# Self-attention scores on two halves of TensorE's rows, each query tile as one unit

## The chip, the cores and the metric

The program runs on one core of a Trainium2 chip. Its engines are TensorE (PE), VectorE (DVE), ScalarE (ACT), GpSimd (POOL) and SyncE (SP); each works through its own list of instructions, and semaphores tie the lists together. The metric is the device time of one execution in microseconds, as the median of several runs.

## The reference

One decoder layer on x of 4 batches x 256 tokens x 256 channels: self-attention, cross-attention over 1601 context tokens, and a mixture of 64 experts; after each a residual and a layer norm. Only the self-attention matters here. It has 32 query heads of 64 channels, 8 key/value heads (4 query heads share one), a causal window of 128 keys and a sink term per head:

```python
logits = jnp.einsum('bqhmd,bkhd->bhmqk', q, k) * SM_SCALE
mask = (j > i) | (j <= i - SLIDING_WINDOW)
logits = jnp.where(mask, -jnp.inf, logits)
m = jnp.max(logits, axis=-1, keepdims=True)
e = jnp.exp(logits - m)
w = e / (jnp.sum(e, axis=-1, keepdims=True) + jnp.exp(s - m))
out = jnp.einsum('bhmqk,bkhd->bqhmd', w, v).reshape(Bv, Tv, N_HEADS * HEAD_DIM)
```

## The kernel before

Self-attention, cross-attention and experts run one after the other. `self_attention` loops over 4 batches. Nothing sets the order but the code: each engine's instructions run as written, and a wait holds up everything behind it on that engine.

A batch has three stages. In the first, PE projects q, k and v for two query tiles of 128 tokens, DVE and POOL apply the rotary factors, PE transposes the results into one of three PSUM banks (`turn`, L240), and ACT copies them to `qT` and `kT` (L500, L504). In `qT` two heads of 64 channels lie one above the other on the 128 partitions. In `kT` the keys of one key head stand twice: rows 0 to 63 in slot 0 and rows 64 to 127 in slot 1, and the other halves are zero (memsets at L330, L331). So one product with 128 rows yields the scores of two heads side by side, half of its rows multiplied by zero.

The second stage goes through 8 groups, one for each key head. A group has three units of one PSUM bank each: unit 0 is query tile 0 (4 heads x 128 keys), units 1 and 2 are query tile 1 (2 heads x 256 keys each). For a unit, `scores` (L265) writes the mask into the bank with a bf16 product of 512 columns (L273) and adds the f32 products (L277). An f32 product appears in the trace as two records. DVE reduces the bank to its maxima (`maxima`, L384) and negates them (L388); ACT takes the exponentials and sums from the bank (`exponentials`, L521), which frees it. DVE forms denominator and reciprocal (`denominators`, L397, L402), POOL multiplies (L472), PE transposes the probabilities in three fills of a `turn` bank (`turn_probs`, L288), DVE copies the fills (`copy_probs`, L410), and for every two groups PE multiplies them with v (`weigh_values`, L299), two key heads in two column halves of 64; ACT copies the result (L533).

The orders are staggered. PE runs scores(0), scores(1), and then for each g: scores(g+2), weigh_values for even g from 2 on, turn_probs(g). DVE runs for each g: maxima(g), denominators(g-1), copy_probs(g-2). `claim_turn` (L219) makes a fill wait until the fill three before it has been copied.

The third stage is the output projection (L320) with residual and norm.

## Time and profile before

| what | us |
|---|---|
| median of 3 runs | 1402.22 (1402.14 to 1406.92) |
| the profiled execution | 1408.18 |
| its span, first to last instruction | 1406.4 |
| PE busy | 1231.0 (88%) |
| DVE busy | 956.7 (68%) |
| ACT busy | 653.3 (46%) |
| POOL busy | 436.2 (31%) |

Busy times are sums over the whole span; the stages have different limits, so a stage has to be read by itself. PE's records overlap, as matmuls are pipelined: the spacing of starts tells what one costs, not its length. PEld is PE's loading of weights. The mean granted clock of TensorE was 0.944 of full speed, and it takes two values only, 1.00 (2.4 GHz) and 0.50 (1.2 GHz). A timeline row merges successive instructions of one line; "x12" says how many, and the bracket tells how long the engine was idle before and what ended it.

### The profile page before, as it was taken

The numbers are of one execution on the slowest core, as the hardware profiler recorded it, in microseconds if no ns is written. First come the engines' busy times: TensorE is split into PE (matmuls) and PEld (weight loads), VectorE is DVE, ScalarE is ACT, GpSimd is POOL, SyncE is SP. The second block draws the span as 40 slices with busy tenths as digits, with TensorE's granted clock in tenths as the row PEclk, the third lists the DMA queues.
The fourth block names the chain that finished last, engine by engine and source line by source line (L and its number), as shares of the span: only waits on it lengthen the run. The fifth ranks groups of instructions, "written<-read, shape, count | busy, mean of one in ns | idle before, by whom it ended". The sixth has DMA issues, their size and how long they took to land. (4 is left out here: it accounts for less than half of the span.)

```text
span 1406.4 us, 24468 instructions
## 1 busy us (share of the span) xinstructions
PE 1231.0 (88%) x7660; PEld 778.1 (55%) x7660; DVE 956.7 (68%) x1904; ACT 653.3 (46%) x1553; POOL 436.2 (31%) x526
## 2 busy tenths in 40 slices
PE   7889899898897598989799879999897699999996
PEld 3445455455455473456445654466343588888884
DVE  6765774774782487868675968767782567767776
ACT  2541450550460275668366846666565233333331
POOL 4444443452551370025100620044000034343432
PEclk9899899899898699999899999999998699999999
DMA  8000000000000001000100010000000333233320
GB/s 308 16 1 0 15 0 0 15 0 0 0 0 24 20 2 48 2 2 2 49 1 2 2 49 2 1 1 1 1 2 0 107 103 125 105 105 109 121 98 30
DMA packets 19531, 51.65 MB, mean 37 GB/s; under 512 B 3629, under 2 KB 7597, under 8 KB 19311
## 3 DMA queue, kind: packets, MB, share of 16 engines
q1 hardware_dynamic: 15965, 39.49, 8.2%
q10 hardware_dynamic: 3474, 11.00, 2.1%
q8 instruction: 50, 0.82, 0.3%
q14 instruction: 42, 0.34, 0.1%
HBM read 49.16 MB, written 1.32 MB: 36 GB/s over the span
## 5 line engine op out<-in xcount | busy, mean ns | idle before, releaser
L1422 ACT ACTIVATE probs<-xscore 128x512 f32<-128x512 f32 (+1 forms) x416 | 225.2, 593 | 117.9 <-PE xscore L895 115.9
L1145 DVE TENSOR_REDUCE mx_part<-wide 128x1 f32<-128x448 f32 x352 | 198.1, 619 | 22.2 <-PE wide L862 21.3
L1609 PE MATMUL gate_up<-h_parts,w_parts 128*128 128x512 f32 x792 | 195.8, 397 | 3.8 <-DVE w_parts L1659 3.8
L1609 PEld LDWEIGHTS gate_up<-h_parts,w_parts 128*128 128x128 f32 x792 | 151.6, 192 | 38.3 <-issue 4.2
L1766 POOL TENSOR_TENSOR act_w<-prod,mix_w 128x512 f32<-128x512 f32 x66 | 107.3, 1626 | 191.9 <-DVE prod L1718 162.8
L895 PE MATMUL xscore<-qTx,kTx 128*128 128x256 bf16 (+1 forms) x832 | 138.0, 283 | 23.8 <-DVE qTx L1170 13.5
L915 PE MATMUL outs<-probs,v 128*32 128x256 f32 (+2 forms) x1792 | 144.4, 397 | 0.1
L521 ACT ACTIVATE probs<-score,negm 128x128 f32<-128x128 f32 (+1 forms) x256 | 103.7, 427 | 61.8 <-DVE negm L388 61.8
L472 POOL TENSOR_TENSOR probs<-probs,rden 128x512 f32<-128x512 f32 x64 | 92.5, 1466 | 127.8 <-DVE rden L402 127.8
L895 PEld LDWEIGHTS xscore<-qTx,kTx 128*128 128x128 bf16 (+1 forms) x832 | 63.7, 100 | 121.9 <-ACT probs L1422 81.5
L1802 ACT ACTIVATE th<-gate_up 128x512 f32<-128x512 f32 x66 | 39.5, 598 | 173.7 <-PE gate_up L1609 173.7
L862 PE MATMUL wide<-kTx,qT 128*128 128x448 bf16 (+1 forms) x448 | 107.6, 341 | 2.3 <-ACT v L1412 1.9
L1621 PE MATMUL y_sum<-act_parts,w_parts 128*128 128x512 f32 x396 | 104.2, 399 | 5.0 <-ACT act_parts L1814 2.6
L277 PE MATMUL score<-kT,qT 128*128 128x256 f32 (+1 forms) x256 | 106.8, 522 | 0.0
L254 PE MATMUL proj<-w_qkv,xT 128*128 128x512 f32 x192 | 91.8, 612 | 10.5 <-DMA b_qkv<-in_qkv_b 9.0
L457 POOL TENSOR_TENSOR y_sin<-hT,sin 128x256 f32<-128x256 f32 x80 | 91.0, 1159 | 31.7 <-DVE hT L360 31.7
L1715 DVE SCALAR_TENSOR_TENSOR gated<-th,gate_up 128x512 f32<-128x512 f32 x66 | 45.5, 689 | 76.2 <-ACT th L1802 76.1
L384 DVE TENSOR_REDUCE mx<-score 128x2 f32<-128x512 f32 (+1 forms) x96 | 66.1, 688 | 37.2 <-PE score L277 36.4
L1621 PEld LDWEIGHTS y_sum<-act_parts,w_parts 128*128 128x128 f32 x396 | 74.5, 189 | 23.6 <-ACT act_parts L1814 4.5
L762 PE MATMUL wide<-w_kv,ctxT 128*128 128x256 f32 (+1 forms) x272 | 75.0, 402 | 5.9 <-DVEq L1023 5.9
L410 DVE COPY probsT<-turn 128x512 f32<-128x512 f32 x96 | 59.8, 683 | 25.7 <-PE turn L288 25.7
L915 PEld LDWEIGHTS outs<-probs,v 128*32 128x32 f32 (+2 forms) x1792 | 35.4, 108 | 67.2 <-issue 35.2
(179 smaller groups left out, 2030.6 us busy)
## 6 DMA issues: line engine op xcount, KB each, us to landing
mix_w<-mix_rows SPq DMA_DIRECT2D x33, 512.0 KB, 3.9
weights<-in_pairs SPq DMA_DIRECT2D x33, 384.0 KB, 4.1
ctxT<-in_ctxT SPq DMA_DIRECT2D x3, 1601.0 KB, 6.8
w_qkv<-in_qkv_wT ACTq DMA_DIRECT2D x3, 1024.0 KB, 9.9
w_out<-in_out_wT ACTq DMA_DIRECT2D x1, 2048.0 KB, 20.3
ctxT<-in_ctxT ACTq DMA_DIRECT2D x1, 1601.0 KB, 21.9
b_qkv<-in_qkv_b ACTq DMA_DIRECT2D x3, 512.0 KB, 10.9
xT<-in_xT SPq DMA_DIRECT2D x4, 256.0 KB, 2.8
```

The costliest lines, as they stand in the source:

```text
L254: mm = nc.tensor.matmul(proj[j % 2][:, :], xT[:, k, q * P:(q + 1) * P], w_qkv[:, k, c * CHUNK:(c + 1) * CHUNK], start=(k == 0), stop=(k == ...
L277: mm = nc.tensor.matmul(score[u][:, e * 2 * w:(e + 1) * 2 * w], qT[:, g * Q_MULT // 2 + pair, q * P:(q + 1) * P], kT[:, g, :, 0:w], start= ...
L472: op = nc.gpsimd.tensor_tensor(p, p, rden[:, g % 3, q, :].unsqueeze(2).broadcast_to([P, Q_MULT, hi - lo]), ALU.mult)
L521: op = nc.scalar.activation(probs[:, g % 3, m, q * P:q * P + w], score[u][:, e * w:(e + 1) * w], ACT.Exp, bias=negm[:, g % 3, q, m:m + 1], ...
L862: nc.tensor.matmul(max_bank(g, i)[:, 0:cols], qT0[:, h, q * P:(q + 1) * P], kT[:, h, lo:lo + cols], start=True, stop=True).then_inc(wide_d ...
L895: mm = nc.tensor.matmul(score[pair][0:n, e * T:(e + 1) * T], kT[:, g * GH + j, t * P:t * P + n], qT[:, g % 2, j, :], start=True, stop=True)
L915: mm = nc.tensor.matmul(outs[32 * j:32 * j + V_COLS, side_, :], v1[0:rows, v_tile, g * GH + j, :], probs[0:rows, (slot + j // 2) % 6, j % ...
L1145: nc.vector.tensor_reduce(mx_part[:, q, e, c - 1:c] if c else mx[:, q, e, 0:1], max_bank(g, i)[:, 0:cols], AX_X, ALU.max).then_inc(mx_read ...
L1422: nc.scalar.activation(probs[0:n, m % 6, :, :].rearrange("p e t -> p (e t)"), score[pair][0:n, :], ACT.Exp).then_inc(exp_done, 1)
L1609: mm = nc.tensor.matmul(gate_up[:, c, s, :], w_parts[:, slot, w, lo:lo + P], h_parts[:, h, k, c * HALF:(c + 1) * HALF], start=(i == 0), st ...
L1621: mm = nc.tensor.matmul(y[:, c, d, :], w_parts[:, slot, w, GU + d * P:GU + (d + 1) * P], act_parts[:, c, a, :], start=(first and i == 0), ...
L1766: nc.gpsimd.tensor_tensor(act_w[:, c, :], prod[:, c, :], mix_w[:, slot, c * HALF:(c + 1) * HALF], ALU.mult)\
```

## The change

The PSUM banks are dealt out anew: `score` takes four banks (query tile x side) in place of three, and `turn` two in place of three. The scores of a query tile are now one unit. Its mask is written into the two banks of the tile, one product for each side. Then come four f32 products of 64 rows each, head 0 of the pair on rows 0 to 63 into side 0, head 1 on rows 64 to 127 into side 1. `kT` loses its second slot and its zeros, and one copy fills it. DVE reduces a tile with one instruction over two banks, and the semaphores count 16 units instead of 24 a batch. `claim_turn` waits for the fill two before.

```diff
-                    for u in range(G_UNITS):
-                        n = g * G_UNITS + u
-                        pe.wait_ge(exp_done, at(b, N_UNITS, max(n - 2, 0)))
-                        heads = range(4) if u == 0 else range(2 * u - 2, 2 * u)
-                        q, w = (0, P) if u == 0 else (1, 2 * P)
-                        m = masks_bf[:, 0:P] if u == 0 else masks_bf[:, P:KEYS]
-                        nc.tensor.matmul(score[u][:, :], ident_bf[:, :],
-                                         m.unsqueeze(1).broadcast_to([P, len(heads), w]), start=True, stop=False)
-                        pairs = range(heads[0] // 2, (heads[-1] + 1) // 2)
-                        for e, pair in enumerate(pairs):
-                            mm = nc.tensor.matmul(score[u][:, e * 2 * w:(e + 1) * 2 * w],
-                                                  qT[:, g * Q_MULT // 2 + pair, q * P:(q + 1) * P],
-                                                  kT[:, g, :, 0:w], start=False, stop=(pair == pairs[-1]))
+                    for q in range(QT):
+                        pe.wait_ge(exp_done, at(b, N_SCORES, max(g * QT + q - 1, 0)))
+                        w = (q + 1) * P
+                        m = masks_bf[:, 0:P] if q == 0 else masks_bf[:, P:KEYS]
+                        for side in range(2):
+                            nc.tensor.matmul(score[:, q, side, 0:2 * w], ident_bf[:, :],
+                                             m.unsqueeze(1).broadcast_to([P, 2, w]), start=True, stop=False)
+                        for e in range(2):
+                            for side in range(2):
+                                r = slice(side * DH, (side + 1) * DH)
+                                mm = nc.tensor.matmul(score[:, q, side, e * w:(e + 1) * w],
+                                                      qT[r, g * Q_MULT // 2 + e, q * P:(q + 1) * P],
+                                                      kT[r, g, 0:w], start=False, stop=(e == 1))
                         mm.then_inc(score_done, 1)
...
-                    if f < 3:
-                        pe.wait_ge(probs_copied, at(b, N_UNITS, 0))
-                    elif f < T_FILLS + 3:
-                        pe.wait_ge(turn_copied, at(b, T_FILLS, f - 2))
+                    if f < N_TURN:
+                        pe.wait_ge(probs_copied, at(b, N_FILLS, 0))
+                    elif f < T_FILLS + N_TURN:
+                        pe.wait_ge(turn_copied, at(b, T_FILLS, f - N_TURN + 1))
                     else:
-                        pe.wait_ge(probs_copied, at(b, N_UNITS, f - T_FILLS - 2))
+                        pe.wait_ge(probs_copied, at(b, N_FILLS, f - T_FILLS - N_TURN + 1))
...
+                    for q in range(QT):
+                        n, w = g * QT + q, (q + 1) * P
+                        dve.wait_ge(score_done, at(b, N_SCORES, n + 1))
+                        nc.vector.tensor_reduce(mx[:, g % 3, q, :].rearrange("p (e s) -> p s e", s=2),
+                                                score[:, q, :, 0:2 * w].rearrange("p s (e k) -> p s e k", e=2), AX_X, ALU.max)\
...
-                            for s in range(2):
-                                rows, lo = slice(s * DH, (s + 1) * DH), 4 * (c - Q_CHUNKS)
-                                op = nc.scalar.activation(kT[rows, lo:lo + 4, s, q * P:(q + 1) * P], src[rows], ACT.Copy)
+                            lo = 4 * (c - Q_CHUNKS)
+                            op = nc.scalar.activation(kT[:, lo:lo + 4, q * P:(q + 1) * P], src, ACT.Copy)
```

On PE, the scores of one group stood in a row before like this (a number behind `score` is the unit's bank, the brackets name the semaphores waited for):

```order
L273 MATMUL score0<-masks_bf,ident_bf1 128x512 [waits exp_done]
L277 MATMUL score0<-kT,qT 128x256 x2
L269 REGISTER_ALU
L273 MATMUL score1<-masks_bf,ident_bf1 128x512 [waits exp_done]
L277 MATMUL score1<-kT,qT 128x512
L269 REGISTER_ALU
L273 MATMUL score2<-masks_bf,ident_bf1 128x512 [waits exp_done]
L277 MATMUL score2<-kT,qT 128x512
```

and now like this, with masks and products of both tiles:

```order
L274 MATMUL score<-masks_bf,ident_bf1 128x256 [waits exp_done]
L274 MATMUL score<-masks_bf,ident_bf1 128x256
L279 MATMUL score<-kT,qT 128x128 x4
L270 REGISTER_ALU
L274 MATMUL score<-masks_bf,ident_bf1 128x512 [waits exp_done]
L274 MATMUL score<-masks_bf,ident_bf1 128x512
L279 MATMUL score<-kT,qT 128x256 x4
```

There are two waits instead of three, and each is followed by work for both banks of a tile; masks (128 rows) and products (64 rows) alternate as before.

Behind them on PE, the three fills of turn_probs of group 1 went through three banks before:

```order
L288 MATMUL turn0<-ident,probs 128x128 [waits probs_copied,normed]
L288 MATMUL turn0<-ident,probs 128x128 x3
L288 MATMUL turn1<-ident,probs 128x128 [waits probs_copied]
L288 MATMUL turn1<-ident,probs 128x128 x3
L288 MATMUL turn2<-ident,probs 128x128 [waits probs_copied]
L288 MATMUL turn2<-ident,probs 128x128 x3
```

and go through two now:

```order
L228 REGISTER_ALU [waits normed]
L290 MATMUL turn1<-ident,probs 128x128 [waits probs_copied]
L290 MATMUL turn1<-ident,probs 128x128 x3
L228 REGISTER_ALU
L290 MATMUL turn0<-ident,probs 128x128 [waits probs_copied]
L290 MATMUL turn0<-ident,probs 128x128 x3
L228 REGISTER_ALU
L290 MATMUL turn1<-ident,probs 128x128 [waits probs_copied]
L290 MATMUL turn1<-ident,probs 128x128 x3
```

The third fill, into turn1, has the same bank as the first of the group and so needs that one's copy.

On DVE, one pass of the staggered loop from the maxima to the reciprocal, before:

```order
L384 TENSOR_REDUCE mx<-score 128x4
L388 TENSOR_SCALAR negm<-mx 128x4
L382 REGISTER_ALU
L384 TENSOR_REDUCE mx<-score 128x2
L388 TENSOR_SCALAR negm<-mx 128x2
L382 REGISTER_ALU
L384 TENSOR_REDUCE mx<-score 128x2
L388 TENSOR_SCALAR negm<-mx 128x2
L391 TENSOR_TENSOR sink_arg<-negm,sinks 128x8
L396 REGISTER_ALU
L397 TENSOR_TENSOR den<-sums,sink_exp 128x8
L402 RECIPROCAL rden<-den 128x8
```

and now:

```order
L382 TENSOR_REDUCE mx<-score 128x2x2
L386 TENSOR_SCALAR negm<-mx 128x4
L381 REGISTER_ALU
L382 TENSOR_REDUCE mx<-score 128x2x2
L386 TENSOR_SCALAR negm<-mx 128x4
L389 TENSOR_TENSOR sink_arg<-negm,sinks 128x8
L394 REGISTER_ALU
L395 TENSOR_TENSOR den<-sums,sink_exp 128x8
L400 RECIPROCAL rden<-den 128x8
```

The copies still follow this row, so they stand behind the maxima of the group two further on and behind a denominator; one reduction and one negation are gone.

## Rows read from the trace of the kernel before

**Rows 1.** Windows of batches 0 and 1; start:end, length, busy us (instructions) by engine, clock
```profile
47.00:105.80 58.80, 53.13 (x233) 29.32 (x233) 41.42 (x96) 31.78 (x144) 23.12 (x16) 0.93 0.00 1
105.80:120.30 14.50, 14.02 (x64) 12.01 (x64) 0.87 (x3) 0.00 (x0) 0.00 (x0) 1.00 0.00 0
120.30:155.00 34.70, 28.56 (x96) 14.07 (x96) 29.28 (x39) 8.80 (x15) 24.67 (x22) 0.94 0.05 15
```

**Rows 2.** Waits of PE from 47 to 105.8 us; total, times, longest
```profile
PE proj L299 <- DVE probsT L410: 3.2, 2, 2.1
```

**Rows 3.** Windows, two stretches in the middle of batch 0
```profile
62.00:74.00 12.00, 12.00 (x60) 6.87 (x58) 10.39 (x25) 7.83 (x40) 7.47 (x6) 1.00 0.01 2
74.00:86.00 12.00, 12.00 (x61) 7.04 (x60) 9.96 (x25) 7.71 (x37) 5.67 (x5) 1.00 0.00 1
```

**Rows 4.** Timeline of PE, 56 to 82 us; start, length, instructions
```profile
58.78 1.02 PE L277 MATMUL score<-kT,qT 128*128 128x512 f32 x2
...
69.00 1.02 PE L277 MATMUL score<-kT,qT 128*128 128x512 f32 x2
69.95 2.79 PE L299 MATMUL proj<-probsT,v 128*64 128x512 f32 x12
72.67 1.53 PE L288 MATMUL turn<-ident,probs 128*128 128x128 f32 x12
74.04 0.38 PE L273 MATMUL score<-masks_bf,ident_bf 128*128 128x512 bf16 x1
...
77.27 1.47 PE L288 MATMUL turn<-ident,probs 128*128 128x128 f32 x12
78.58 0.38 PE L273 MATMUL score<-masks_bf,ident_bf 128*128 128x512 bf16 x1
```

**Rows 5.** Timeline of PE and of ACT, start of the stage
```profile
43.37 1.97 PE L240 MATMUL turn<-ident,k_twice 128*128 128x128 f32 x8 [3.38 <-DVE k_twice L350]
46.99 0.61 PE L273 MATMUL score<-masks_bf,ident_bf 128*128 128x512 bf16 x1 [1.65 <-ACT kT L504]
...
44.52 2.41 ACT L504 ACTIVATE kT<-turn 64x512 f32<-64x512 f32 x4 [3.90 <-PE turn L240]
```

**Rows 6.** Timeline of PE and its window, of PEld; weight loads
```profile
1094.40 7.09 PE L1584 MATMUL y_sum<-w_router,hT 128*128 128x65 f32 x32 [4.62 <-DMA w_router<-in_router_wT]
...
1094.40:1101.50 7.10, 7.10 (x33) 7.10 (x34) 0.96 (x1) 0.84 (x1) 0.00 (x0) 0.50 0.31 108
...
70.43 0.14 PEld L299 LDWEIGHTS proj<-probsT,v 128*64 128x64 f32 x2 [0.29 <-issue]
```

**Rows 7.** Groups of DVE by shape, reductions of cross-attention; busy us, mean ns
```profile
L1145 DVE TENSOR_REDUCE mx_part<-wide 128x1 f32<-128x448 f32 x352 | 198.1, 619 | 22.2 <-PE wide L862 21.3
...
L1145 DVE TENSOR_REDUCE mx<-wide 128x1 f32<-128x257 f32 x96 | 36.3, 419 | 46.8 <-PE wide L862 39.0 <-issue 7.8
```

**Rows 8.** Timeline of ACT, four exponentials of 256 columns and the next
```profile
71.60 0.49 ACT L521 ACTIVATE probs<-score,negm 128x256 f32<-128x256 f32 x1
...
73.39 0.24 ACT L526 ACTIVATE sink_exp<-sink_arg 128x8 f32<-128x8 f32 x1
```

**Rows 9.** Timeline of DVE, last reduction of scores(7) and the copies
```profile
89.42 0.69 DVE L384 TENSOR_REDUCE mx<-score 128x2 f32<-128x512 f32 x1 [0.18 <-PE score L277]
...
90.82 1.89 DVE L410 COPY probsT<-turn 128x512 f32<-128x512 f32 x3
```

**Rows 10.** Timeline of PE, behind scores(7)
```profile
89.22 1.47 PE L288 MATMUL turn<-ident,probs 128*128 128x128 f32 x12
92.76 4.49 PE L299 MATMUL proj<-probsT,v 128*64 128x512 f32 x12 [2.07 <-DVE probsT L410]
```

**Rows 11.** Windows, granted clock at both ends of the stage
```profile
47.00:51.89 4.89, 4.89 (x10) 2.86 (x11) 1.28 (x3) 1.50 (x8) 0.00 (x0) 0.50 0.01 2
...
89.44:92.85 3.41, 1.34 (x14) 1.11 (x14) 3.31 (x9) 2.32 (x12) 1.92 (x2) 1.00 0.00 0
92.85:96.26 3.41, 3.41 (x10) 0.95 (x12) 1.20 (x2) 0.00 (x0) 3.07 (x3) 0.50 0.00 0
```

More of the change, by code:

```diff
@@ L142, in self_attention @@
         proj = [psum(f"proj{i}", [P, CHUNK]) for i in range(2)]
-        turn = [psum(f"turn{i}", [P, CHUNK]) for i in range(3)]
-        score = [psum(f"score{i}", [P, CHUNK]) for i in range(G_UNITS)]
+        turn = [psum(f"turn{i}", [P, CHUNK]) for i in range(N_TURN)]
+        score = psum("score", [P, QT, 2, CHUNK])
         consts_in = sem("consts_in")
@@ L287, in turn_probs @@
                         for m in range(Q_MULT):
[L288 removed]
+                            mm = nc.tensor.transpose(turn[f % N_TURN][:, m * P:(m + 1) * P],
                                                      probs[:, g % 3, m, u * P:(u + 1) * P], keep.ident[:, :])
@@ L508, in exponentials @@
                 def exponentials(g):
-                    for u in range(G_UNITS):
-                        n = g * G_UNITS + u
-                        act.wait_ge(negm_ready, at(b, N_UNITS, n + 1))
-                        if u == 0:
+                    for q in range(QT):
+                        n, w = g * QT + q, (q + 1) * P
+                        act.wait_ge(negm_ready, at(b, N_SCORES, n + 1))
+                        if q == 0:
                             if g >= 3:
@@ L516, in exponentials @@
                                 act.wait_ge(den_ready, at(b, N_GROUPS, g - 2))
-                            heads, q, w = range(4), 0, P
-                        else:
-                            heads, q, w = range(2 * u - 2, 2 * u), 1, 2 * P
-                        for e, m in enumerate(heads):
-                            op = nc.scalar.activation(probs[:, g % 3, m, q * P:q * P + w], score[u][:, e * w:(e + 1) * w],
+                        for m in range(Q_MULT):
+                            e, side = m // 2, m % 2
+                            op = nc.scalar.activation(probs[:, g % 3, m, q * P:q * P + w], score[:, q, side, e * w:(e + 1) * w],
                                                       ACT.Exp, bias=negm[:, g % 3, q, m:m + 1], scale=SM_SCALE,
```

34 lines of the change are left out of this document (13 added, 21 removed).

## The prediction

> **What bounds the kernel now.** I first cut the span into stages [rows 1]. The four batches of self-attention fill some 450 us; one batch is 35 us of projection and turning, 59 us of scoring, turning of probabilities and weighting, and an output projection of 14.5 us. Only the 59 us stage and its start are touched, so four times 59 us, 17% of the span, is what the change can act on. The rest of the span shares no line with it. Next, what PE waits for in that stage: it is idle for 5.7 of 58.8 us [rows 1], 3.2 of them for DVE's copies [rows 2] and most of the others at the start. In the middle of the stage [rows 3] PE is busy in every microsecond of two 12 us stretches (12.00 of 12.00) and DVE for 10 of 12, ACT (overlap of its records included) for under 8. So PE sets the pace, but DVE is only some 2 us in 12 behind it. That is the first thing to see: whatever PE is given back beyond that goes nowhere.
>
> How a pair of groups runs is in the PE timeline [rows 4]. The three score units of a group go from 74.04 to 77.27: 3.23 us, three times a mask of 0.215 and 0.86 of f32 products. Then 12 transposes take 1.31 (77.27 to 78.58), and next come the scores of the following group, ending (78.58 + 3.23) at 81.81: 4.54 us for a group without weigh_values. One with it, 69.86 to 77.27, takes 7.41. The pair is 11.95.
>
> **What is removed.** One, two half-height copies of kT become one. ACT's four take 2.41 us and PE starts its scores when they end, at 46.99 [rows 5]. After: the first copy starts at 44.52 and lasts 0.60; the last needs the transposes that end at 45.34, so it ends near 45.96 and PE starts near 46.03. Gain 0.95 us a batch, on the path. The two zeroing memsets stand at the program's start, where every engine waits for the first loads; I take 0.
>
> Two, PE's products. Before, a product of 64 real rows runs over 128 rows with half of kT zero. Now there are four products of 128 and four of 256 columns instead of two of 256 and two of 512, with each neighbouring pair in different row halves. The trace has no row tiles, but weigh_values puts two f32 products in two column halves: 12 records of 512 columns take 2.72 us (69.95 to 72.67 [rows 4]), where 12 serial ones at 0.43 would need 5.16. So a pair costs what one does. If that holds for rows, products cost 4 x 0.107 + 4 x 0.213 = 1.28, half of 2.58; masks have the same columns as before, 0.64. PE: 1.92 instead of 3.23 a group. If it does not hold, nothing is saved.
>
> **What is added.** One, changes of form. Into the 64-column form: products end at 69.00 + 2 x 0.43 = 69.86, the next starts at 69.95, and the first of six pairs is longer (2.72 is 6 x 0.43, plus 0.15 of which 0.1 is the way out). So 0.15 in. Out: 0.1, and 0.06 in the transposes (12 take 1.37, against 1.31 without a change). The weights loaded behind a change are uncovered; for row tiles they are 128 columns wide, not 64, which I put at 0.05 more, as much again as is seen for 64: 0.20 in, 0.11 out to a bf16 mask, 0.15 out to a transpose. A group has 2 x 0.20 + 0.11 = 0.51 inside its scores, so 2.43 us, and 0.15 behind them; where weigh_values follows, that change exists already. Bounds: 0, if the array changes for free, and twice these, since no row of this form exists. I take the middle because both directions of the one change that is traced agree.
>
> Here stands a rule of the Trainium skill: "TensorE: Matmul & The Clock Gate", LDWEIGHTS, says loading time goes by columns and not by rows. It bears on this change, as 16 loads replace 8. By that rule, with loads one at a time, the first query tile would cost 8 x 0.11 rather than 0.43: 14 us over 32 groups, 1433. The 0.11 is from the trace: 32 f32 products of only 65 columns take 7.10 us, 0.222 each, at a clock of 0.50 [rows 6]. But the loads of a column pair run side by side (two records in 0.14 [rows 6]), so neither the sum nor a chance rests on it.
>
> Two, fewer and larger units on DVE. Reduction of 448 columns takes 619 ns, of 257 columns 419 [rows 7]: 1.05 ns a column, so 512 more add 0.54. A unit of query tile 1 is 0.72 + 0.54 = 1.25 us until its negation. DVE's sum falls by some 0.28 a group (one start-up and one negation less), but now nothing of tile 1 can be reduced until all its four products are done, and the four exponentials behind it (4 x 0.45 [rows 8]) release the bank as one.
>
> Three, which decides, two turn banks in place of three. The third fill of a group now needs DVE's copy of the first one of the same group, and DVE copies only after the maxima of group g+2 and the denominators of g+1. From the end S of the scores: 0.20 until DVE starts (scores(7) end at 89.22, [rows 9, 10]), 1.40 from the start of a reduction to the first copy (89.42 to 90.82 [rows 9], with negation, sum, denominator and reciprocal between), and 0.54 for the longer reduction: first copy at S + 2.14, done 0.68 later, PE goes on at S + 2.87 and ends the fill (0.44) at S + 3.31. PE by itself needs 0.15 + 1.31. Before, a third bank let PE go on and DVE's work was hidden behind the next scores. So:
> - group without weigh_values: 3.31 + 2.43 = 5.74, against 4.54.
> - group with it: PE is 2.72 in weigh_values, the first fill ends at S + 3.31, copy and hand-over take it to S + 4.25, third fill S + 4.69, with scores 7.12, against 7.41.
>
> **The sum, one batch.** Start: scores of groups 0 to 2 end at 58.78 + 0.86 = 59.64 now. After: 46.03, plus 2.43 at half clock, as there now [rows 11] (4.87) = 50.9; then twice the chain of query tile 1, scores, reduction 1.25 + 0.45 of lags, exponentials 1.79 + 0.1, next scores 1.59 (0.53 + 1.06), i.e. 3.6 + 1.59 each: 61.2. That is +1.6, the 0.95 included. Groups 0 to 4: now 59.64 to 89.22 (start of the transposes behind scores(7) [rows 10]), 29.6; after 3 x 5.74 + 2 x 7.12 = 31.5: +1.9. End: weigh_values waits for DVE's copies already, 2.07 us [rows 10]; the copies come 0.6 to 0.7 later: +0.7. Together +4.2, times four batches: +17 us. On the profiled execution, 1408.2 (span 1406.4 and 1.8 around it), that is 1425; the median shown is 6.0 lower, so I predict 1419.
>
> With free changes of form the chain of the start loses 1.5 to 2 and the groups 2 to 2.5 us a batch, 16 in all: +0 or 1, 1403. Doubled: 16 more, 1435.
>
> The Trainium skill has the same warning in general words: "TensorEngine Tiling (Array Packing)", PSUM Bottleneck, says that tiling makes TensorE faster but not the emptying of PSUM. By that alone the result is no gain, 1402; the rows above add the loss through the third fill.
>
> **Rivals.**
> - The clock. Before weigh_values PE is idle for 2.07 us [rows 10], and from 92.85 to 96.26 the granted clock is 0.50, i.e. 1.2 GHz, though PE is busy again; up to 92.85 it was 1.00, with PE busy for 1.34 of the 3.41 us shown [rows 11]. The changed kernel has such holes: 1.7 us before scores(1) of tile 1, some 2.6 before scores(2), 1.8 in each group without weigh_values. At half clock through the start, two units cost 1.59 more each: +13 us in all, 1432. One more stretch like that of 92.85 to 96.26 in each batch (half of 3.41 lost) makes 1439. Against it: the holes of the groups lie between stretches of dense work like those at 1.00 in [rows 3].
> - Row halves do not overlap. Products stay 2.57 and the changes come on top: 1.28 us x 32 = 41 more, 1460. The column pairs speak against it.
> - No difference: changes of form nearly free, or DVE's chain shorter than I read; 1402, between 1396 and 1409.
> - Faster. PE's own work sets the pace and the third fill does not wait. Then each batch gains 0.95 and 8 x (1.31 - 0.66) = 5.2: 6.2 x 4 = 25 us, 1377. It decides where DVE's first copy is done before the two fills, 1.02 us, are. My chain says 2.8 us; already today the copy starts 1.6 us after the end of the scores (89.22 to 90.82 [rows 9, 10]).
> - The change does not do what it says: then products appear in the trace as 128*128; the operands' 64 rows leave little room for that, and I give it nothing of its own.
>
> **Chances.** Forecast 0.45, clock 0.22, no overlap 0.08, no difference 0.17, faster 0.08. A difference under 0.5% (7 us) can't be told from none. Faster 0.08; within 0.5%: 0.17 and the low edge of the forecast, 0.19; slower 0.73. The range leaves out the no-overlap case and the faster one: 1399 to 1444. The forecast alone, by the bounds of the form changes, is 1408 to 1430.
>
> **What would show it.** kT copies of 128x512, about 0.6, and scores starting 0.95 earlier after the last transposes. Product records of 64*128 in pairs at one start, scores of a group 2.4 us from the first mask to the last product. PE idle before the third fill of groups 0, 1, 3 and 5, released by DVE's copy, 1.8 us each; DVE idle for scores grown. The reduction of tile 1 at 1.23 us. The stage 59 grown to 62 to 63, the projection and output stages the same. I am wrong if PE does not wait at the third fill, if scores take over 3 us a group, or if the stretches of 0.50 become more.

## The result, and the profile after

The changed kernel takes 1428.45 us (median of 4 runs, 1426.16 to 1431.37), the kernel before on the same chip 1402.18. The ratio is 1.0184, with an interval of 1.0151 to 1.0217: slower by about 26 us. The profiled execution took 1431.37 with a span of 1429.5, which is 23.1 more than before. One thing on the kernel before has to be known for what follows: its executions do not all take one time (on one chip six of 18 took 1397 to 1400 us at a mean granted clock of 0.953 to 0.955, the other twelve 1405 to 1408 at 0.945 to 0.948), and the profiled one, 1408.18 at 0.944, is of the longer kind.

First the stages. These are the windows of the changed kernel: the scoring stage of batch 0, its output projection, and the scoring stages of batches 1, 2 and 3. The columns are those of [rows 1]: start and end, length, busy time of PE, PEld, DVE, ACT and POOL, each with its number of instructions, and then the granted clock.

```profile
50.01:115.51 65.50, 50.23 (x305) 27.51 (x305) 38.23 (x80) 32.20 (x144) 23.14 (x16) 0.89 0.00 1
115.51:130.07 14.56, 14.05 (x64) 12.04 (x64) 0.90 (x3) 0.00 (x0) 0.00 (x0) 1.00 0.00 1
163.80:228.33 64.53, 49.90 (x304) 27.37 (x305) 38.30 (x80) 32.20 (x144) 23.14 (x16) 0.90 0.00 0
276.62:344.30 67.68, 53.86 (x305) 29.34 (x305) 38.29 (x80) 32.20 (x144) 23.14 (x16) 0.83 0.00 0
392.50:460.30 67.80, 53.99 (x304) 29.48 (x305) 38.29 (x80) 32.20 (x144) 23.13 (x16) 0.83 0.00 0
```

Read them against [rows 1]. The stage of batch 0 grew from 58.8 to 65.5. PE's busy time went down, from 53.1 to 50.2, and so did DVE's, from 41.4 to 38.2. PE's idle time went up from 5.7 to 15.3. The two batches with the granted clock at 0.83 are 3.2 longer than batch 1. The output projection is the same.

Second, what PE waits for in self-attention as a whole (engine, line, whom it waited for: total, times, longest):

```profile
PE turn L290 <- DVE probsT L408: 30.9, 32, 1.7
PE score L274 <- ACT probs L516: 15.3, 8, 2.5
...
PE proj L301 <- DVE probsT L408: 6.3, 8, 0.8
...
PE turn L242 <- ACT qT L498: 2.4, 1, 2.4
```

The first row is the wait ahead of a fill for a bank of turn: seven third fills a batch, and a second fill (0.2 us) in the last group. The second is the mask of a tile waiting for the exponentials of that tile one group earlier, twice a batch, in the start of the stage. The kernel before had nothing of the first and 1.3 us of the second (0.3 once a batch); there the wait ahead of weigh_values was the largest of the stage [rows 2], and over four batches that one has shrunk from 12.8 to 6.3.

Third, one stretch of PE's timeline, with the two kinds of group:

```profile
67.46 1.17 PE L290 MATMUL turn<-ident,probs 128*128 128x128 f32 x8
70.19 0.66 PE L290 MATMUL turn<-ident,probs 128*128 128x128 f32 x4 [1.56 <-DVE probsT L408]
70.68 0.38 PE L274 MATMUL score<-masks_bf,ident_bf 128*128 128x256 bf16 x2
70.99 0.71 PE L279 MATMUL score<-kT,qT 64*128 64x128 f32 x8
71.64 0.60 PE L274 MATMUL score<-masks_bf,ident_bf 128*128 128x512 bf16 x2
72.17 1.14 PE L279 MATMUL score<-kT,qT 64*128 64x256 f32 x8
73.24 1.09 PE L290 MATMUL turn<-ident,probs 128*128 128x128 f32 x8
75.96 0.66 PE L290 MATMUL turn<-ident,probs 128*128 128x128 f32 x4 [1.63 <-DVE probsT L408]
...
79.01 2.79 PE L301 MATMUL proj<-probsT,v 128*64 128x512 f32 x12
...
83.27 0.66 PE L290 MATMUL turn<-ident,probs 128*128 128x128 f32 x4 [0.45 <-DVE probsT L408]
...
86.33 1.09 PE L290 MATMUL turn<-ident,probs 128*128 128x128 f32 x8
```

From one pair of fills to the next, 67.46 to 73.24 and 73.24 to 79.01, a group without weigh_values takes 5.78; from 79.01 to 86.33, one with it takes 7.32. Before it was 4.54 and 7.41 [rows 4]. The scores themselves take 2.56 (70.68 to 73.24) and no longer 3.23. The 12 transposes, which took 1.31 in one piece, are now two fills, a hole of 1.6, and a third. So the scores got 0.67 faster and the group 1.24 slower.

On DVE, right behind the scores of 67.46, stands the chain that the hole waits for:

```profile
67.58 1.23 DVE L382 TENSOR_REDUCE mx<-score 128x4 f32<-128x1024 f32 x1 [3.42 <-PE score L279]
...
69.14 0.17 DVE L395 TENSOR_TENSOR den<-sums,sink_exp 128x8 f32<-128x8 f32 x1
...
69.46 0.67 DVE L408 COPY probsT<-turn 128x512 f32<-128x512 f32 x1
```

The copy starts 2.00 behind the scores, against 1.60 before (89.22 to 90.82 [rows 9, 10]), and PE goes on at 70.19, which is 2.73 behind them.

Fourth, the start of the stage in batch 0, on PE and the granted clock over it. The first row stands in the projection stage:

```profile
25.38 0.63 PE L242 MATMUL turn<-ident,roped 128*128 128x128 f32 x4 [2.39 <-ACT qT L498]
...
50.01 0.60 PE L274 MATMUL score<-masks_bf,ident_bf 128*128 128x256 bf16 x2 [0.76 <-ACT kT L501]
57.95 1.03 PE L274 MATMUL score<-masks_bf,ident_bf 128*128 128x512 bf16 x2 [2.53 <-ACT probs L516]
64.49 1.03 PE L274 MATMUL score<-masks_bf,ident_bf 128*128 128x512 bf16 x2 [1.81 <-ACT probs L516]
...
50.01:54.00 3.99, 3.99 (x18) 2.35 (x20) 0.86 (x2) 1.26 (x7) 0.00 (x0) 0.50 0.00 0
54.00:57.40 3.40, 1.41 (x14) 0.65 (x12) 2.35 (x5) 1.69 (x9) 0.00 (x0) 1.00 0.01 2
57.40:67.46 10.06, 7.71 (x30) 3.69 (x30) 2.98 (x7) 5.41 (x29) 2.89 (x2) 0.50 0.00 0
...
286.10:299.80 13.70, 11.14 (x50) 6.35 (x48) 7.58 (x17) 5.71 (x29) 5.79 (x4) 0.50 0.00 0
```

The two waits of 2.53 and 1.81 are those for the exponentials. Behind 3.4 us in which PE was busy for 1.41, the clock is at 0.50 (1.2 GHz) for 10 us. In batch 2 such a stretch lasts 13.7 us, 6.7 of them behind the start, in the first groups. The start, from the first mask to the end of scores(2), grew from 12.65 (46.99 to 59.64) to 17.45 (50.01 to 67.46). In batches 1 to 3 it takes 16.5 to 16.6, against 12.9 to 13.1 before.

All four batches, from the first projection product to the first mask, and from there to the output projection:

| | batch 0 | 1 | 2 | 3 |
|---|---|---|---|---|
| projection stage, before | 38.02 | 35.44 | 35.41 | 35.39 |
| after | 40.74 | 33.72 | 33.66 | 33.68 |
| scoring stage, before | 58.78 | 59.00 | 59.13 | 59.20 |
| after | 65.50 | 64.53 | 67.74 | 67.76 |

The scoring stages give +29.4 us, the projection stages -2.5, and at the output projection of batch 3 the changed kernel is 27.3 behind (0.3 of it from the very start). Some 4 of these come back in the rest of the program, which the change does not touch: 1.6 at a wait for the router's weights (4.6 before, 3.0 now), the rest in small pieces whose cause was not followed. The medians differ by 26.

### The profile page after: what moved, and what is told of

Same layout as the page of the kernel before. It is cut to its first block and busy times, and to the rows that moved or that the text cites. A ratio compares the mean times of both kernels' runs of the same rounds, so it can differ in the third digit from the quotient of the medians.

```text
span 1429.5 us, 24926 instructions
## 1 busy us (share of the span) xinstructions
PE 1221.9 (85%) x7948; PEld 771.8 (54%) x7948; DVE 940.3 (66%) x1838; ACT 645.2 (45%) x1537; POOL 436.3 (31%) x526
## 5 line engine op out<-in xcount | busy, mean ns | idle before, releaser
L1604 PEld LDWEIGHTS gate_up<-h_parts,w_parts 128*128 128x128 f32 x792 | 151.8, 192 | 38.2 <-issue 4.0
L382 DVE TENSOR_REDUCE mx<-score 128x4 f32<-128x512 f32 x64 | 61.2, 957 | 70.5 <-PE score L279 70.4
L290 PE MATMUL turn<-ident,probs 128*128 128x128 f32 x384 | 59.1, 292 | 30.9 <-DVE probsT L408 30.9
L408 DVE COPY probsT<-turn 128x512 f32<-128x512 f32 x96 | 62.8, 685 | 29.7 <-PE turn L290 28.9
L279 PE MATMUL score<-kT,qT 64*128 64x256 f32 (+1 forms) x512 | 74.7, 421 | 0.0
```

The source lines that it names most:

```text
L1604: mm = nc.tensor.matmul(gate_up[:, c, s, :], w_parts[:, slot, w, lo:lo + P], h_parts[:, h, k, c * HALF:(c + 1) * HALF], start=(i == 0), st ...
```

## The experiments

The change makes three things at once: turn has two banks, a unit of query tile 1 is coarse (one wait, one reduction, one release for 1024 columns), and products run on row halves. All kernels here compute the whole result. The ratios are to the kernel before on the same chip, in percent with the interval; the stage is that of batches 0 to 3; the waits are PE's over all four batches, ahead of a fill for DVE's copy (first number) and of a mask for exponentials (second). The last column counts the batches, of four, in which the third weigh_values runs at the clock 0.50; there its 12 records take 4.1 to 4.4 us from start to start and not 2.72, so a kernel can gain or lose up to 7 us there beside what its edit does to the waits.

| kernel | turn banks | units | products | against before | scoring stage | waits | at 0.50 |
|---|---|---|---|---|---|---|---|
| before | 3 | fine | 128 rows | | 58.8 59.0 59.1 59.2 | 0, 1.3 | 4 |
| e1 | 2 | fine | 128 rows | +1.6 (1.2 to 2.1) | 64.0 63.3 63.2 63.2 | 24.2, 1.3 | 0 |
| e6 | 3 | coarse | 128 rows | +2.4 (1.9 to 2.9) | 68.4 66.4 68.6 64.0 | 0, 31.2 | 3 |
| e2 | 2 | coarse | 128 rows | +3.9 (3.4 to 4.3) | 73.3 73.1 73.0 72.9 | 34.8, 19.0 | 4 |
| e11 | 3 | coarse | halves, tile 1 | +0.8 (0.5 to 1.1) | 59.9 62.4 62.4 59.9 | 0, 25.8 | 2 |
| e4 | 3 | fine | halves, tile 1 | 0.0 (-0.1 to 0.2) | 57.5 56.6 59.3 59.3 | 0, 13.3 | 2 |
| changed | 2 | coarse | halves | +1.8 (1.5 to 2.2) | 65.5 64.5 67.7 67.8 | 30.9, 15.3 | 2 |

**Two turn banks alone (e1).** The kernel before with two banks of turn (N_TURN is 2) and nothing else:

```diff
-        turn = [psum(f"turn{i}", [P, CHUNK]) for i in range(3)]
+        turn = [psum(f"turn{i}", [P, CHUNK]) for i in range(N_TURN)]
...
-                        pe.wait_ge(probs_copied, at(b, N_UNITS, f - T_FILLS - 2))
+                        pe.wait_ge(probs_copied, at(b, N_UNITS, f - T_FILLS - N_TURN + 1))
```

> The kernel before with one edit: two turn banks in place of three (the eighth PSUM bank stays unused). Theory (the third fill of a group waits for DVE's copy of the first): a group without weigh_values goes from 4.54 to 6.0 us (first copy 1.60 us after the scores end at the earliest, 0.73 until PE goes on, 0.44 fill, 3.23 scores), one with it from 7.41 to 7.9; with 2.4 us of waiting for ACT's first copies in batch 0 that is 4 to 4.5 us a batch, about 1421. Rival (changes of array form and the coarser units make the loss): 1402, no more than 3 us off.

Measured: 1426.39 us (1423.62 to 1432.18), ratio 1.0162 (1.0120 to 1.0205), about +23, 5 us above what I expected. In PE's timeline of this kernel a third fill stands behind its hole, in a group without weigh_values:

```profile
87.34 0.66 PE L289 MATMUL turn<-ident,probs 128*128 128x128 f32 x4 [1.59 <-DVE probsT L411]
```

The holes are 0.8 to 1.6 in such groups and 0.4 in the others, much as in the changed kernel. So the third fill's wait does not need row halves or coarse units; it comes from the bank that was taken away.

**All but the row halves (e2).** The changed kernel with kT in two slots with zeros, and products of 128 rows:

```diff
-                                r = slice(side * DH, (side + 1) * DH)
                                 mm = nc.tensor.matmul(score[:, q, side, e * w:(e + 1) * w],
-                                                      qT[r, g * Q_MULT // 2 + e, q * P:(q + 1) * P],
-                                                      kT[r, g, 0:w], start=False, stop=(e == 1))
+                                                      qT[:, g * Q_MULT // 2 + e, q * P:(q + 1) * P],
+                                                      kT[:, g, side, 0:w], start=False, stop=(e == 1))
```

> The changed kernel with its banks, units and waits, but kT with zeros in two slots and products over 128 rows: eight products of 128 rows a group, no change of form inside the scores. Theory (row halves run at the same time and save 1.28 us of products for 0.66 us of changes, and PE's scores are on the path): scores of a group 3.2 us instead of 2.4, a group without weigh_values 6.4 instead of 5.8, the start about 3 us longer, ACT's kT copies 0.9 us longer: 6 to 7 us a batch, about 1455. Rival (the changes of form eat what the row halves save): 1425 to 1432, as the changed kernel.

Measured: 1460.92 us (1454.77 to 1463.98), ratio 1.0387 (1.0342 to 1.0431), +54, 6 more than I expected. The scores of a group, in PE's timeline:

```profile
72.39 0.38 PE L275 MATMUL score<-masks_bf,ident_bf 128*128 128x256 bf16 x2
72.61 1.06 PE L279 MATMUL score<-kT,qT 128*128 128x128 f32 x8
73.50 0.59 PE L275 MATMUL score<-masks_bf,ident_bf 128*128 128x512 bf16 x2
73.94 1.89 PE L279 MATMUL score<-kT,qT 128*128 128x256 f32 x8
75.66 0.60 PE L290 MATMUL turn<-ident,probs 128*128 128x128 f32 x4
```

They take 3.27 (72.39 to 75.66), the changed kernel's 2.56. The 16 records of products cost 0.89 and 1.72 from start to start here, 0.65 and 1.07 there, the changes of form included. So the row halves do overlap, and they are worth 54 - 26 = 28 us beside everything else the change does. The rival without overlap would have been this kernel and the changes of form on top; it falls.

**Coarse units alone (e6).** Three turn banks, products of 128 rows, but both banks of query tile 1 waited for, reduced and released as one:

```diff
-                        pe.wait_ge(exp_done, at(b, N_UNITS, max(n - 2, 0)))
+                        if u < 2:
+                            pe.wait_ge(exp_done, at(b, N_SCORES, max(g * QT + u - 1, 0)))
...
-                        mm.then_inc(score_done, 1)
+                        if u != 1:
+                            mm.then_inc(score_done, 1)
```

> The kernel before with one part of the change: query tile 1 as one unit of two score banks (one reduction over both, one release behind its four exponentials); products over 128 rows, three turn banks, kT with zeros. Theory (a coarse unit is a longer chain, scores of tile 1 to reduction 1.25 to four exponentials 1.8 and back, 3.6 us, of which a group without weigh_values covers only 1.31 + 1.08): about 1.2 us of waiting for exponentials in each of four groups and 2 to 3 us more at the start, 25 to 30 us in all, 1427 to 1435. Rival (units only shift work, PE's sum is the same): 1402 to 1408.

Measured: 1436.09 us (1432.29 to 1438.05), ratio 1.0238 (1.0187 to 1.0289), +33. PE's waits, and two places of its timeline, one in the start and one behind it:

```profile
PE score L275 <- ACT probs L523: 31.2, 20, 2.4
...
61.86 0.53 PE L275 MATMUL score<-masks_bf,ident_bf 128*128 128x512 bf16 x1 [2.41 <-ACT probs L523]
...
69.37 0.39 PE L275 MATMUL score<-masks_bf,ident_bf 128*128 128x512 bf16 x1 [1.10 <-ACT probs L523]
```

That is just above the 25 to 30 us that I expected, and the largest single loss. With fine units the first bank of tile 1 is written while the exponentials of the second still run; with coarse ones the chain products, one long reduction, four exponentials, next mask is serial. The two losses add up within their intervals, some 6 to 7 us either way each: 23 + 33 against the 54 of both together.

**Row halves on coarse units with three turn banks (e11).** The kernel of the last experiment, with the products of tile 1 on row halves (those of tile 0 stay at 128 rows, for there are only three banks):

```diff
+                    for e in range(2):
+                        for side in range(2):
+                            r = slice(side * DH, (side + 1) * DH)
+                            mm = nc.tensor.matmul(score[:, 1 + side, e * 2 * P:(e + 1) * 2 * P],
+                                                  qT[r, g * Q_MULT // 2 + e, P:2 * P],
+                                                  kT[r, g, side, 0:2 * P], start=False, stop=(e == 1))
```

> Coarse units and three turn banks as in the run with coarse units alone, and tile 1 of each group on row halves, one unit of two banks. It stands between the changed kernel and the kernel before: what it lacks of the change is the two turn banks and tile 0 on row halves. Theory (a coarse unit's chain, 3.6 us from its last product back to its mask, is shortened by row halves only in the 2.15 us of PE's part, now 1.5): 0.65 us less a group where the chain binds and 1.5 less at the start, 1414 to 1420. Rival (row halves bring nothing, or the clock eats it): 1430 or more.

Measured: 1415.44 us (1408.97 to 1418.26), ratio 1.0081 (1.0053 to 1.0109), as expected. Row halves give back 22 of the 33 us, because here the products stand in a chain that PE waits on. With its third turn bank this kernel is 14 us better than the changed one, though only two thirds of its product columns are on halves.

**Row halves on the kernel before (e4).** The same products, with fine units and three turn banks:

```diff
+                    for side in range(2):
+                        pe.wait_ge(exp_done, at(b, N_UNITS, max(n + 1 + side - 2, 0)))
+                        nc.tensor.matmul(score[1 + side][:, :], ident_bf[:, :], ..., start=True, stop=False)
+                    for e in range(2):
+                        for side in range(2):
+                            ...
+                            if e == 1:
+                                mm.then_inc(score_done, 1)
```

> The kernel before with one part of the change: query tile 1 alone is scored on row halves, side 0 into the second score bank and side 1 into the third, each reduced and released by itself as before; tile 0, kT with its zeros, three score banks and three turn banks stay. Theory (the loss is in the turn banks and the coarse units, row tiling itself gains): scores of a group 2.6 us instead of 3.23, a pair of groups bound by DVE at some 10.5 instead of 11.95 us, so 1385 to 1392. Rival (changes of form decide): 1402 or slower.

Measured: 1405.40 us (10 runs, 1402.54 to 1408.09), ratio 1.0001 (0.9986 to 1.0016). PE's waits and two rows of its timeline:

```profile
PE proj L305 <- DVE probsT L417: 15.5, 8, 2.7
...
PE score L277 <- ACT probs L528: 11.7, 23, 0.8
...
53.45 0.39 PE L277 MATMUL score<-masks_bf,ident_bf 128*128 128x512 bf16 x1 [0.80 <-ACT probs L528]
...
92.75 2.79 PE L305 MATMUL proj<-probsT,v 128*64 128x512 f32 x12 [2.73 <-DVE probsT L417]
```

The gain that I expected is missing, and the rival's number came without its cause. In the middle of the stage a pair of groups takes 11.2 to 11.3 (74.51 to 85.82 in batch 0) and no longer 11.95, so row halves with their changes of form do pay there. Three things take the gain away. In the start, short waits for exponentials make the time from the first mask to the first transposes 0.9 to 1.0 longer in batches 0, 2 and 3 (14.58 against 13.60 in batch 0): both banks of tile 1 must now be free before its first product. From the second to the third weigh_values it takes 11.03 where it took 10.86, with a wait of 2.73 in place of 2.07 [rows 10], for DVE's last reductions and copies come no earlier. This has to do with the form too, as both banks of tile 1 are now complete at one moment and DVE stands idle ahead of the first of them, in this row of its timeline:

```profile
88.58 0.69 DVE L391 TENSOR_REDUCE mx<-score 128x2 f32<-128x512 f32 x1 [0.59 <-PE score L282]
```

And the clock: the products of this weigh_values run at full clock in batches 0 and 1 (2.79, against 4.49 before) and at half in batches 2 and 3 (4.4). So the first two stages become 1.3 and 2.4 shorter and the last two not at all.

**The third fill later (e5).** The changed kernel with scores(g+3) of tile 0 put between the second and the third fill, and those of tile 1 behind the third:

```diff
+                        if u == 2 and g + 3 < N_GROUPS:
+                            scores(g + 3, (0,))
...
+                    if g + 3 < N_GROUPS:
+                        scores(g + 3, (1,))
```

> The changed kernel with PE's order altered: the third fill of a group stands behind query tile 0 of the next scores, so that the wait for DVE's copy is covered by 0.85 us of scores. Theory (wait at the third fill): 0.85 us less in each of five groups and some less behind, 4 to 5 us a batch, 1408 to 1412; PE's idle time before the third fill falls from 1.6 to under 0.8 us. Rival (exponentials of tile 1 and the clock set the pace): under 1% gained, 1420 or more.

Measured: 1418.26 us (1414.28 to 1422.50), ratio 1.0106 (1.0070 to 1.0143), 11 us better than the changed kernel; that lies between theory and rival. The wait at the third fill falls from 30.9 to 10.8, but that for exponentials grows from 15.3 to 23.2. Of 20 us of waits that the order fills, 11 arrive; the rest turns up at the coarse unit's mask.

**Masks of both tiles first (e3).** The changed kernel with both tiles' masks ahead of all products, which saves two changes of form a group:

```diff
                         for side in range(2):
                             nc.tensor.matmul(score[:, q, side, 0:2 * w], ident_bf[:, :],
                                              m.unsqueeze(1).broadcast_to([P, 2, w]), start=True, stop=False)
+                    for q in range(QT):
+                        w = (q + 1) * P
                         for e in range(2):
```

> The changed kernel with both tiles' masks ahead of both tiles' products, so that a group changes the array's form twice and not four times. Theory (a change costs 0.1 to 0.2 us and PE's scores are on the path through the third fill): 0.3 us less a group, 5 to 8 us in all, 1420 to 1424, if the wait of tile 0 for the exponentials of tile 1 costs no more than 0.1 us a group. Rival (changes are hidden by the waits): 1428 or slower.

Measured: 1435.34 us (1433.01 to 1436.05), ratio 1.0238 (1.0190 to 1.0286): 7 us slower than the changed kernel, by intervals that just overlap, and outside what I expected. The wait for exponentials rose from 15.3 in 8 to 23.6 in 16. The mask of tile 1 now stands ahead of tile 0's products, so these wait too, and everything behind them. In the middle of the stage a group with weigh_values falls from 7.32 to 7.01 (77.80 to 84.81), by the two changes of form that are saved, but one without stays at 5.75 (72.05 to 77.80), since its hole belongs to DVE. The start is 1.3 longer in batch 0 (18.7 from the first mask to the end of scores(2)) and 2.0 to 2.5 in the others. So the rival's number came, but not by its cause: the changes are not hidden. What the order does to the waits is larger than what the changes of form cost.

**One of three copies on ACT, with row halves (e7).** If DVE's list ends the stage, its third copy of a group should be moved. The kernel of the row halves on fine units, with the third fill copied by ACT behind its exponentials:

```diff
+                def copy_third(g):
+                    act.wait_ge(turn_done, at(b, TR_FILLS, T_FILLS + g * G_UNITS + 3))
+                    if g >= 2:
+                        act.wait_ge(pv_done, at(b, N_PAIR, g // 2))
+                    nc.scalar.activation(probsT[:, g % 2, 2, :], turn[2][:, :], ACT.Copy).then_inc(third_copied, 1)
```

> The kernel with tile 1 on row halves and three turn banks, and DVE's copy of the third fill moved to ACT. Theory (with tile 1 on row halves the stage is bound by DVE, 10.3 us a pair of groups, and at its end by DVE's copies, so what PE gained was given back at weigh_values): DVE has 1.2 us less a pair and PE's 10.6 becomes the bound, end of the stage 1 to 1.5 us earlier: 1385 to 1393. Rival (exponentials bound it): 1400 or more.

Measured: 1398.18 us (10 runs, 1394.79 to 1399.64), ratio 0.9955 (0.9934 to 0.9976). Faster, but far less than expected.

**The same copy on ACT, without row halves (e9).** The same diff, on the kernel before.

> The kernel before, with only DVE's copy of the third fill moved to ACT. Theory (PE bounds the middle, 12.0 us a pair, DVE's copies only the end of the stage): 1 us a batch, 1397 to 1401. Rival (DVE's sum already bounds the stage before): 1385 to 1393, as with row halves.

Measured: 1393.25 us (10 runs, 1390.41 to 1397.07), ratio 0.9928 (0.9906 to 0.9950), and so better than with row halves, against my expectation. But little of it is DVE's work as such. In the middle of the stage a pair of groups still takes 11.95. In each batch of the profiled execution the stage is some 3.2 shorter: 1.0 up to the first weigh_values, 0.5 in the wait ahead of the third, and 1.7 because the third now runs at full clock in all four batches. The third weigh_values of batch 0 of the two, first with row halves, then without:

```profile
91.80 4.49 PE L313 MATMUL proj<-probsT,v 128*64 128x512 f32 x12 [2.13 <-DVE probsT L425]
```

```profile
90.43 2.80 PE L307 MATMUL proj<-probsT,v 128*64 128x512 f32 x12 [1.52 <-DVE probsT L418]
```

With row halves PE waits longer at this place, 2.13, and the 12 products behind it run at 1.2 GHz and take 4.49; without, the wait is 1.52 and they take 2.80 at 2.4 GHz. That is 1.4 to 1.7 us a time, in three batches of four. In the start, row halves also bring short waits for exponentials (11.2 us in 23 waits, against 1.3 in 4). The Trainium skill, "TensorEngine Tiling (Array Packing)", PSUM Bottleneck, advises to empty PSUM with both ScalarE and VectorE when tiling is used. The second engine pays here with row tiles (7 us) and without any (10 us, more than half of them by the clock).

**The best kernel (e10).** The last one, and the second half-height copies of kT of query tile 1 given to DVE, which is idle there:

```diff
+                    nc.vector.tensor_copy(kT[DH:P, 4 * i:4 * i + 4, 1, P:2 * P],
+                                          turn[f % 3][DH:P, :].rearrange("p (n t) -> p n t", n=4)).then_inc(kT_half, 1)
...
-                            for s in range(2):
+                            for s in range(2 - q):
```

> The kernel before with DVE's copy of the third fill on ACT and, for the last two fills of a batch's keys, the lower half-height copy of kT on DVE beside ACT's upper one. Theory (PE waits for four copies of ACT before the scores, DVE is idle there): scores start 0.9 to 1.2 us earlier in each batch, 1387 to 1390. Rival (the two read the same bank and slow each other, or DVE starts its first reduction later): 1393, as without it.

Measured: 1387.94 us (1386.49 to 1390.97), ratio 0.9897 (0.9863 to 0.9930). Faster than the kernel before and the changed one, and as expected; from e9 it can't be told by the intervals alone, and the wait is what shows the gain. The scores of batch 0 start here:

```profile
44.88 0.61 PE L282 MATMUL score<-masks_bf,ident_bf 128*128 128x512 bf16 x1 [0.95 <-DVE kT L389]
```

PE waits 0.95 in place of 1.65 [rows 5]. Most of what the change gained on this wait, by one copy less on the path, is thus had without row halves: the two half-height copies run on two engines at once.

**Row halves once more, on the best kernel, from group 3 on (e12).** There the start is left alone (`scores` takes the old form for the first three groups, N_WHOLE, and that of e4 after them).

```diff
+                    if g < N_WHOLE:
+                        ...
+                        return
```

> The same, and tile 1 on row halves for groups 3 to 7 only, where no start-up chain waits for exponentials. Theory (row halves gain in the middle, 0.8 us a pair of groups, and lose at the start of the stage): 1 to 1.5 us less a batch, 1382 to 1385. Rival (DVE bounds the end of the stage, what PE gains is given back at weigh_values): as without row halves, within 2 us.

Measured: 1389.45 us (1388.36 to 1390.41), ratio 0.9904 (0.9874 to 0.9935), the same as the best kernel. PE's wait ahead of weigh_values, first without row halves, then with them:

```profile
PE proj L309 <- DVE probsT L425: 9.0, 8, 1.5
```

```profile
PE proj L332 <- DVE probsT L453: 11.5, 8, 2.1
```

The rival's number came, but its cause is only a part of what happened. From the first to the second weigh_values it takes 11.16 here and 11.95 in the best kernel: the 0.8 that I expected. From the second to the third it is 10.42 against 10.31, so there PE's gain becomes a longer wait for DVE, 2.13 in place of 1.52. And behind this longer wait the clock falls:

```profile
88.74 4.49 PE L332 MATMUL proj<-probsT,v 128*64 128x512 f32 x12 [2.13 <-DVE probsT L453]
```

In batches 0 to 2 weigh_values and what stands behind it, up to the fourth one, take 8.3 to 8.4 in place of 7.2, which is more than the 0.8. In batch 3 they run at full clock, and from the first transposes on the stage is 0.7 shorter than in the best kernel. So row halves do gain in the middle of the stage; a part of what PE gains goes into a wait for DVE, and the clock behind that wait takes the rest.

## Why the prediction was right, and where it was not

Forecast were 1419 and slower, 1399 to 1444. It is slower, 9 us above the forecast, and nearer to the 1432 of the rival on the clock. Point by point:

- **kT in one copy.** Forecast: 0.95 us a batch. The copies take 0.60 (16 of them, 8.8 us), and PE's wait at the first mask is 0.76 in place of 1.65: 0.9. Right. In batches 1 to 3 the projection stage shrank by 1.7, since the transposes ahead also ran at full clock (1.09 in place of 1.97 for eight).
- **Missed: two turn banks in the projection stage.** I counted the banks only among probabilities. In batch 0 the third fill of q waits 2.39 for ACT's copy, whose engine starts only behind a DMA and a table load, as the first two rows of ACT's timeline of the changed kernel show. Behind this hole the next eight projection records take 5.13 at a mean clock of 0.67, where they took 3.44 at 1.00; the last two rows are these two stretches, after and before. The hole and the clock behind it are once in the program; the projection stage of batch 0 is 2.7 longer instead of 0.95 shorter.

```profile
22.73 1.28 ACT L489 ACT_TABLE_LOAD   x1 [22.73 <-DMA b_out<-in_out_b]
...
24.65 1.07 ACT L498 ACTIVATE qT<-turn 128x512 f32<-128x512 f32 x2
...
25.84:30.97 5.13, 5.13 (x10) 2.05 (x9) 1.56 (x2) 0.60 (x1) 1.45 (x2) 0.67 0.92 362
...
23.61:27.05 3.44, 3.44 (x11) 1.48 (x10) 3.32 (x5) 2.63 (x6) 3.27 (x4) 1.00 1.08 393
```

- **Products in pairs, changes of form.** Forecast: 1.92 of masks and products and 0.66 of changes a group, 0.15 of it behind the scores: 2.58 in all. Measured: 2.56 (70.68 to 73.24). From the masks to the first products, 70.68 to 70.99, is 0.31: two masks of 0.107 and 0.10. The eight records behind them take 0.65, four pairs of 0.107 and 0.22. So in and out of row halves is 0.32 together. Right. The Trainium skill's rule on loading ("TensorE: Matmul & The Clock Gate", LDWEIGHTS: time goes by columns), read as one load at a time, would have made these eight 0.88 and more; the two loads of a pair run side by side, as the column pairs had shown. The eight loads of tile 0 take 0.52 in all:

```profile
70.99 0.52 PEld L279 LDWEIGHTS score<-kT,qT 64*128 64x128 f32 x8 [0.21 <-issue]
```
- **The reduction of 1024 columns.** Forecast: 1.25. Measured: 1.225 as a mean of 32. Right.
- **The third fill.** Forecast: first copy at S + 2.14, PE on at S + 2.87, groups of 5.74 and 7.12. Measured: S + 2.00, S + 2.73, groups of 5.78 and 7.32. Groups 0 to 4 grew by 2.4 where 1.9 were forecast (67.46 to 99.48, 32.0). Right in place and size, and e1 shows that the bank causes it.
- **The start.** Forecast: 15.2 from S to the end of scores(2), +2.55 when counted from S. Measured: 17.45, +4.8. This is the term that was mis-sized. The chain is as forecast: 3.57 from the end of tile 1 to its next mask, both times, with the waits of 2.53 and 1.81 in it. But I priced the work behind them, scores of a tile 1, at 1.59 and full clock; it took 2.97 each time, as the clock was 0.50 from 57.4 to 67.46. The rival on the clock had named just that, 13 us in all, and my own list said that I am wrong if the stretches of 0.50 become more: this sign came. In batches 2 and 3 the stretch of 0.50 is 13.7 us and reaches into the first groups, which makes them 1.8 longer; the third weigh_values at half clock adds 1.4, and so these batches are 3.2 longer than batch 1. What decides in which batches it does so stays open.
- **The end.** Forecast: +0.7. Measured: -0.5 in batch 0 (99.48 to 115.51, 16.0, against 16.5). Up to the third weigh_values it is the forecast 0.7 (4.23 against 3.54), and the fills behind it add 0.5; the clock, which I had left out, takes 1.7 off. There weigh_values runs at full clock in batches 0 and 1 (103.71, 2.80), where the one at 92.76 took 4.49 before. In batches 2 and 3 it does not (4.15).
- **The weight of the terms.** I wrote that two turn banks decide. Alone they cost 23 us; the coarse units alone cost 33, and the row halves give back 28 of the 54. I had the coarse unit's chain only in the start and in the length of a reduction. So it is in part luck that the whole came out within 9 us: the price of coarse units and what row halves give back inside them were one term to me, and it came out small because the two nearly cancel.
- **The rival faster, and PE's own pace.** It named the right point, whether DVE's first copy is done before two fills are. It is in the last group only. That PE's gain goes nowhere beyond DVE's two microseconds in twelve was not put to the test: on three banks and fine units row halves took 0.65 to 0.8 off a pair of groups (e4, e12), less than that, and even of these a part went into a longer wait for DVE.
- **Two readings.** Of PE's 5.7 us of idle time, 1.3 stand at the end of the stage, ahead of the output projection, and not at the start. And the stage, counted from the first mask, was to grow by 4.2 and the 0.95 that the mask comes earlier, so to 64 and not, as I wrote, to 62 to 63.

In the profiled executions 1425 was forecast and 1431.4 came. The scoring stages were to grow by 5.15 each (4.2 and the 0.95 of the kT copy) and grew by 7.35, which is 8.8 more in four (5.2 more in the starts, 5.7 more in the groups, 3.6 of these by the clock in batches 2 and 3, and 2.1 less at the ends); the projection stages lie 1.3 above their forecast and the first product 0.3; some 4 came back behind self-attention. The median is 9 above the forecast, because the profiled execution stands 2.9 over its median here, and stood 6.0 over it before.

## What to carry to other kernels

A tiling that halves an engine's products but takes banks for it has to be priced by the banks: here a bank of turn cost 23 us and the joining of two banks into one unit 33, while the products gave back 28 at most, and nothing on balance on a kernel with three banks and fine units. Ask which wait ends last in each part of the stage; moving one copy from DVE to ACT and one half-copy from ACT to DVE gave 14 us with no change to PE's work, about half of them by a clock that stayed up behind a shorter hole. A faster engine that comes earlier to the same wait can lose twice, when the work behind the longer hole runs at half clock.

## What the runs showed of the hardware

Two f32 products in different row halves cost what one does: products of 256 columns in pairs take 1.07 for eight records, and 1.72 as 128-row ones. Going into row halves and out again costs 0.32 us at full clock. A reduction over two PSUM banks at once costs 1.225 for 1024 columns against 0.688 for 512, so its fixed part is 0.15. The clock at weigh_values number three of each batch went with the hole ahead of it only in part: with 1.52 us of idle PE it was at 1.00 in all four batches of two kernels (e9, e10), with 2.06 at 0.50 in all four before, with 2.13 in three of four of two others (e7, e12), with 2.46 in two (e11), with 2.60 in three (e6) and with 2.73 in two (e4). Where two holes followed each other, one ahead of the third fill and 0.78 ahead of weigh_values, it was at 0.50 in none of four with 1.31 ahead of the fill (e1), in two of four of the changed kernel and of e5 and three of e3 with 1.70, and in all four with 1.84 (e2). In the changed kernel a stretch of 0.50 in the start lasted 10.1 us in batch 0 and 13.7 in batch 2, with the same instructions. Why it differs from batch to batch, no run here tells.
